# An attention and expert block on eight cores: maxima turned by plain transposes, first-stage work moved between engines, a new work order

**Profile.** How to read it: one execution, slowest core, us unless ns; L and a number is a source line. 1 busy time by engine, 2 the same in 40 slices (tenths; PEclk the granted TensorE clock), 3 DMA queues, 4 the chain that set the end, 5 groups by cost and what they waited for, 6 DMA issues and landing times.

```text
span 157.6 us, 3585 instructions; the slowest of 8 cores (155.0 to 157.6 us)
## 1 busy us (share of the span) xinstructions
PE 147.8 (94%) x1155; PEld 106.8 (68%) x1155; DVE 114.4 (73%) x417; ACT 97.9 (62%) x224; POOL 63.9 (41%) x115
## 2 busy tenths in 40 slices
PE   7998996699999999999999999999999997999992
PEld 2366886595655556566665576557767996999992
DVE  6798979849969889999589869923223378975572
ACT  6847764449876665567666667687865756422320
POOL 7796211299963548530023114325126367200000
PEclk9999999779999999999999999999999999999999
DMA  3675998121200003100000000000000000010001
GB/s 90 149 291 184 239 324 284 61 73 62 69 21 2 8 27 86 33 8 4 10 0 0 8 7 0 0 12 0 2 4 0 2 4 0 0 37 0 0 2 33
DMA packets 5260, 8.42 MB, mean 53 GB/s; under 512 B 618, under 2 KB 4458, under 8 KB 4858
## 3 DMA queue, kind: packets, MB, share of 16 engines
q1 hardware_dynamic: 5098, 7.87, 16.1%
q10 hardware_dynamic: 144, 0.33, 0.8%
HBM read 4.99 MB, written 0.26 MB: 33 GB/s over the span
## 4 chain that ended last, share of the span: by engine, by line
PE 79%; POOL 5%; issue 5%; DVE 4%; DMA 3%; ACT 3%; DVEq 0%; POOLq 0%
PE ps L1381 14%; PE ps L1257 14%; PE ps L1299 13%; PE ps L1319 11%; PE ps L1403 9%; PE ps L1282 3%; DMA xs<-x 3%; PE ps L1209 3%; POOL rs L620 2%; PE ps L1283 2%; PE ps L1143 1%; PE ps L1220 1%; ACT qop L1000 1%; PE ps L1329 1%; PE ps L1180 1%
## 5 line engine op out<-in xcount | busy, mean ns | idle before, releaser
L1078 ACT ACTIVATE probs<-ps 128x512 f32<-128x512 f32 (+1 forms) x80 | 41.5, 555 | 13.1 <-PE ps L1299 12.4
L819 DVE CUSTOM_DVE_ANT_0 unread<-ps,hidden_s 128x512 bf16<-128x512 f32 (+1 forms) x64 | 36.5, 619 | 6.6 <-PE ps L1257 6.3
L1257 PE MATMUL ps<-kop,qop 128*128 128x512 f32 (+1 forms) x96 | 33.6, 400 | 1.8 <-ACT qop L1000 1.4
L1299 PE MATMUL ps<-qop,kop 128*128 128x512 f32 (+1 forms) x80 | 29.8, 403 | 0.3 <-ACT probs L1078 0.2
L675 POOL TENSOR_SCALAR_AFFINE_SELECT probs<-probs 64x256 f32<-64x256 f32 x32 | 12.9, 411 | 36.9 <-ACT probs L1078 36.4
L1257 PEld LDWEIGHTS ps<-kop,qop 128*128 128x128 f32 x96 | 17.2, 192 | 8.9 <-DVE rowmax L819 4.1
L819 DVE CUSTOM_DVE_ANT_0 unread<-ps,hidden_s,first_max 128x256 bf16<-128x256 f32 (+1 forms) x32 | 18.8, 613 | 4.1 <-PE ps L1257 3.8
L1319 PE MATMUL ps<-probs,vop 128*9 128x256 f32 (+3 forms) x384 | 20.1, 327 | 0.0
L1381 PE MATMUL ps<-h_head,w_head 128*128 128x256 f32 x64 | 19.6, 306 | 0.2 <-DVE shared L937 0.2
L1299 PEld LDWEIGHTS ps<-qop,kop 128*128 128x128 f32 x80 | 14.3, 188 | 5.8 <-ACT probs L1078 3.2
L1381 PE MATMUL ps<-h_head,w_rest 128*128 128x256 f32 x64 | 18.0, 282 | 0.0
(11 more groups left out here) (136 smaller groups left out, 246.9 us busy)
## 6 DMA issues: line engine op xcount, KB each, us to landing
w_s<-w SPq DMA_DIRECT2D x3, 1024.0 KB, 10.6
kop<-parts SPq DMA_DIRECT2D x12, 128.0 KB, 2.6
hidden_s<-later_params SPq DMA_DIRECT2D x1, 964.5 KB, 6.9
xs<-x SPq DMA_DIRECT2D x4, 128.0 KB, 4.3
kop<-probs SPq DMA_DIRECT2D x1, 512.0 KB, 7.7
mix_s<-mix_params ACTq DMA_DIRECT2D x1, 323.5 KB, 4.3
qop<-maxrows SPq DMA_DIRECT2D x8, 32.0 KB
yo<-shared SPq DMA_DIRECT2D x4, 64.0 KB, 2.3
```

What stands on the lines that cost most here:

```text
L819: v.tensor_tensor_reduce(out=unread[n % 2][:, 0:end - at], in0=max_b[n % MAX_BANKS][:, 0:end - at], in1=hidden[:, SEQ - W * (t + 1) + at:S ...
L1078: a.activation(probs_of(m)[:, i:i + n, at:at + w], exp_b[e % EXP_BANKS][:, 0:n * w].rearrange("p (i q) -> p i q", i=n), ACT.Exp, scale=SCALE)\
L1257: t_.matmul(max_b[n % MAX_BANKS][:, 0:end - at], queries_of(g, i, slice(t * P, (t + 1) * P)), keys_of(g, i, slice(at, end)), start=True, s ...
L1299: t_.matmul(to, kop[:, g, (j + s) * P:(j + s + 1) * P].bitcast(F32R), qop[:, g, i:i + n, h * HALF + first:(h + 1) * HALF].bitcast(F32R), s ...
```

**Old kernel.**

| | us |
|---|---|
| median of 3 runs | 159.71 (157.96 to 160.47) |
| the profiled execution, its time | 159.34 |
| its span, slowest core (4) | 157.6 |
| spans of all cores | 155.0 to 157.6 |
| TensorE, matmuls busy | 147.8 (94%) |
| VectorE busy | 114.4 (73%) |
| ScalarE busy | 97.9 (62%) |
| GpSimd busy | 63.9 (41%) |

**Task.**

```python
def feature_map(x):
    return jnp.exp(-jnp.square(x) * 0.5)
# first block, on _layernorm(x): H = 16 heads of HD = 8
q = feature_map((x @ Wq + bq).reshape(b, s, H, HD))
k = feature_map((x @ Wk + bk).reshape(b, s, H, HD))
v = (x @ Wv + bv).reshape(b, s, H, HD)
coeff = jnp.sum(q * k, axis=-1, keepdims=True)
x = x + (coeff * v).reshape(b, s, H * HD) @ Wo + bo
# second block, on _layernorm(x)
h = layernorm(x, ln1_scale, ln1_shift)
#   attention: causal, 16 heads of 8
scores = jnp.einsum('bqhd,bkhd->bhqk', q, k)
scores = jnp.where(mask, -jnp.inf, scores)
attn = jax.nn.softmax(scores / np.sqrt(HEAD_DIM), axis=-1)
ctx = jnp.einsum('bhqk,bkhd->bqhd', attn, v)
x1 = xn + ctx @ wo + bo
#   experts: 8, hidden 256, top 2
h = layernorm(x1, ln2_scale, ln2_shift)
topk_scores, topk_idx = jax.lax.top_k(h @ gate_w, 2)
h = jax.nn.silu(h @ w1[e]) * (h @ w2[e]);  out_e = h @ w3[e]
out = x + x1 + sum_e weight[e] * out_e
```

**Patch.** The squared forms are summed by GpSimd instead of VectorE. Of the first two chunks' queries ScalarE places three of four heads instead of two. The two blind memsets go from GpSimd to VectorE. The maxima are no longer split by two products (an fp32 one with the identity, and an fp32r one of the negated maximum, `relief`): VectorE now writes the fp32r head and the rest, and TensorE turns them by a transpose; `relief` and `identr` are gone. The loads of w1 and w2 go from the SyncE queue to ScalarE's queue, behind `signs`; w3 is loaded later, ordered by the scheduler. Many durations of the scheduler's table change, and with them the order on every engine.

```diff
-FILL_FIRST, CHUNK_FIRST = 18.0, 1.0
-EASE = 0.1
+FILL_FIRST, CHUNK_FIRST = 9.0, 1.0
+EASE = 0.0
-PLACED_BY_ACT = (2, 2, 4, 4)
+PLACED_BY_ACT = (3, 3, 4, 4)
...
-    pool("blind", 0, 1.5)
-    pool("ones", 0, 1.1)
+    pool("ones", 0, 0.8)
-    dve("zero_queries", 1, 4.0)
+    dve("zero_queries", 1, 3.2)
+    dve("blind", 0, 1.2)
...
-        dve("square_sum", c, 0.33, ("squares", c), *if_(c >= 2, ("features", c - 2)))
+        pool("square_sum", c, 0.7, ("squares", c), *if_(c >= 2, ("features", c - 2)))
...
-        pe("q_spread", c, 0.6, ...
+        pe("q_spread", c, 0.9, ...
-        act("q_place", c, 0.5 * PLACED_BY_ACT[c], ...
+        act("q_place", c, 0.62 * PLACED_BY_ACT[c], ...
-            dve("q_place_v", c, 0.6 * (HG - PLACED_BY_ACT[c]), ...
+            dve("q_place_v", c, 0.68 * (HG - PLACED_BY_ACT[c]), ...
+    unit("act", "w_loaded", 0, 1.2, 10.0, ("signs", 0))
     for n in range(EXPERTS):
-        act("w_heads", n, 0.55, ("x_loaded", NC - 1), ...
+        act("w_heads", n, 0.55, ("w_loaded", 0), ...
...
+        if h == 1:
+            sp("down_loaded", 0, 0.45, 5.0, ("residual_moved", 0), ("max_placed", NG - 1))
...
-        act("max_spread", c, 0.35, ("maximum", LAST_MAX[c]), *if_(c >= 2, ("turn_max", c - 2)))
-        pe("turn_max", c, 0.4, ("max_spread", c), ...
-        act("max_rows", c, 0.35, ("turn_max", c), ...
+        dve("max_spread", c, 0.25, ("maximum", LAST_MAX[c]), *if_(c >= 2, ("turn_max", c - 2)))
+        pe("turn_max", c, 0.17, ("max_spread", c), ...
+        act("max_rows", c, 0.28, ("turn_max", c), ...
...
-        pool("unseen", n, 0.8, ("exponential", LAST_OF_TILE[m, s]))
+        pool("unseen", n, 0.4, ("exponential", LAST_OF_TILE[m, s]))
-        pe("context", m, 0.3 + HG * sum(w / 2250 for w in widths), ...
+        pe("context", m, 0.1 + HG * sum(w / 2250 for w in widths), ...
-        pe("turn_context", c, 0.25, ("context_out", c))
+        pe("turn_context", c, 0.15, ("context_out", c))
-        pe("project", h, 0.5, ("att_turned", h))
+        pe("project", h, 0.4, ("att_turned", h))
-        pe("gate", h, 0.2, ("z_turned", h))
+        pe("gate", h, 0.36, ("z_turned", h))
-    act("silu_table", 0, 1.5, ...
+    act("silu_table", 0, 2.2, ...
-        pe("down", m, 0.9, ...
+        pe("down", m, 0.82, ...
...
-                        sp.wait_ge(sem("mix_params_loaded"), 16)
-                        sp.wait_ge(sem("later_params_loaded"), 16)
-                        for n, w in enumerate((w1, w2)):
-                            sp.dma_start(w_s[n][:, :, :], w).then_inc(w_in[n], 16)
-                        sp.dma_start(w3_s[:, :, :, :], w3).then_inc(sem("down_loaded"), 16)
+                def down_loaded(_):
+                    sp.dma_start(w3_s[:, :, :, :], w3).then_inc(sem("down_loaded"), 16)
...
-                    g_.tensor_copy(identr[:, :].bitcast(F32R), ident[:, :])
...
+                def square_sum(c):
+                    pool.wait_ge(sem("squares"), c + 1)
+                    if c >= 2:
+                        pool.wait_ge(sem("features"), c - 1)
+                    g_.tensor_tensor(sqs[c % 2], sqa[c % 2], sqb[c % 2], ALU.add).then_inc(sem("square_sum"), 1)
...
-                for some in spread + relief:
+                for some in spread:
                     v.memset(some[:, :, :], 0.0).then_inc(sem("spread_cleared"), 1)
...
+                def blind(_):
+                    v.memset(blind_queries, MASKED).then_inc(sem("blind_made"), 1)
+                    v.memset(blind_keys, 0.0).then_inc(sem("blind_made"), 1)
...
+                def max_spread(c):
+                    g, h = CONTEXTS[c]
+                    parted = sem("max_parted")
+                    dve.wait_ge(sem("maximum"), LAST_MAX[c] + 1)
...
+                    places = spread[c % 2][:, :, :].rearrange("p t (i x) -> p t i x", i=HG)
+                    head, rest = places[:, :, :, 0], places[:, :, :, SHARE]
+                    own_max = rowmax[:, g, :, tiles_of(h)].rearrange("p i t -> p t i")
+                    v.tensor_copy(head.bitcast(F32R), own_max).then_inc(parted, 1)
+                    dve.wait_ge(parted, c + 1)
+                    v.tensor_tensor(rest, own_max, head, ALU.subtract).then_inc(sem("max_spread"), 1)
...
+                def w_loaded(_):
+
+                    act.wait_ge(sem("later_params_loaded"), 16)
+                    for n, w in enumerate((w1, w2)):
+                        a.dma_start(w_s[n][:, :, :], w).then_inc(w_in[n], 16)
...
-                def max_spread(c):
...
-                    a.copy(places(spread)[:, :, :, 0:SHARE + 1:SHARE], own_max.to_broadcast([P, TH, HG, 2]))
-                    a.mul(places(relief)[:, :, :, SHARE:SHARE + 1].bitcast(F32R), own_max, -1.0).then_inc(sem("max_spread"), 1)
...
                 def turn_max(c):
                     pe.wait_ge(sem("max_spread"), c + 1)
-                    if c == 0:
-                        pe.wait_ge(sem("ones"), 1)
                     misc_free(("turn_max", c))
                     for t in range(TH):
-                        to = misc[0:MAX_ROWS, t * P:(t + 1) * P]
-                        t_.matmul(to, spread[c % 2][:, t, 0:MAX_ROWS], ident[:, :], start=t == 0, stop=False)
-                        last = t_.matmul(to, relief[c % 2][:, t, 0:MAX_ROWS].bitcast(F32R), identr[:, :].bitcast(F32R),
-                                         start=False, stop=t == TH - 1)
+                        last = t_.transpose(misc[0:MAX_ROWS, t * P:(t + 1) * P], spread[c % 2][:, t, 0:MAX_ROWS], ident[:, :])
                     last.then_inc(sem("turn_max"), 1)
```

More of the change, by code:

```diff
@@ L163, in work_order @@
         pool("x_bias", c, 0.67, ("x_normal", c))
-        pe("turn", c, 0.3, ("x_normal", c), *if_(c, ("turned", c - 1)))
+        pe("turn", c, 0.22, ("x_normal", c), *if_(c, ("turned", c - 1)))
         act("turned", c, 0.3, ("turn", c), *if_(c >= 2, ("values", c - 2), ("forms", c - 2)))
@@ L180, in work_order @@
         dve("x1_normal", c, 0.52, ("x1_root", c), *if_(c >= 2, ("turn1", c - 2)))
-        pe("turn1", c, 0.3, ("x1_normal", c), *if_(c, ("turned1", c - 1)))
+        pe("turn1", c, 0.22, ("x1_normal", c), *if_(c, ("turned1", c - 1)))
         act("turned1", c, 0.46, ("turn1", c), *if_(c >= 2, ("v", c - 2)))
-        pe("k", c, 0.68, ("turned1", c), *if_(c, ("k_rests", c - 1)))
+        pe("k", c, 0.7, ("turned1", c), *if_(c, ("k_rests", c - 1)))
         pe("v", c, 0.45, ("turned1", c), ("k", c), ("v_out", c - 1) if c else ("values_out", NC - 1))
-        pe("q_spread", c, 0.6, ("k_rests", c), ("signs", 0), *if_(c, ("q_place", c - 1)), *if_(0 < c <= 2, ("q_place_v", c - 1)))
+        pe("q_spread", c, 0.9, ("k_rests", c), ("signs", 0), *if_(c, ("q_place", c - 1)), *if_(0 < c <= 2, ("q_place_v", c - 1)))
         if c == 0:
             act("signs", c, 1.2, ("values_out", 0))
-        act("q_place", c, 0.5 * PLACED_BY_ACT[c], ("q_spread", c), ("zero_queries", 0), ("zero_queries", 1))
+        act("q_place", c, 0.62 * PLACED_BY_ACT[c], ("q_spread", c), ("zero_queries", 0), ("zero_queries", 1))
         if PLACED_BY_ACT[c] < HG:
-            dve("q_place_v", c, 0.6 * (HG - PLACED_BY_ACT[c]), ("q_spread", c), ("zero_queries", 0), ("zero_queries", 1))
+            dve("q_place_v", c, 0.68 * (HG - PLACED_BY_ACT[c]), ("q_spread", c), ("zero_queries", 0), ("zero_queries", 1))
         act("k_heads", c, 0.4, ("k", c))
@@ L196, in work_order @@
        ("zero_queries", 2), ("zero_queries", 3), ("x_loaded", NC - 1))
+    unit("act", "w_loaded", 0, 1.2, 10.0, ("signs", 0))
     for n in range(EXPERTS):
-        act("w_heads", n, 0.55, ("x_loaded", NC - 1), *if_(n == 0, ("v_out", NC - 1)))
+        act("w_heads", n, 0.55, ("w_loaded", 0), *if_(n == 0, ("v_out", NC - 1)))
     for n in range(2 * EXPERTS):
@@ L203, in work_order @@
         for s in range(3):
-            pool("residual", 3 * h + s, 1.2, ("x1_deviation", h))
+            pool("residual", 3 * h + s, 1.11, ("x1_deviation", h))
+        if h == 1:
+            sp("down_loaded", 0, 0.45, 5.0, ("residual_moved", 0), ("max_placed", NG - 1))
         sp("residual_moved", h, 1.8, 2.3, ("residual", 3 * h + 2), ("max_placed", NG - 1))
@@ L213, in work_order @@
     for c, (g, h) in enumerate(CONTEXTS):
-        act("max_spread", c, 0.35, ("maximum", LAST_MAX[c]), *if_(c >= 2, ("turn_max", c - 2)))
-        pe("turn_max", c, 0.4, ("max_spread", c), *if_(c == 0, ("q_place", NC - 1)))
-        act("max_rows", c, 0.35, ("turn_max", c), *if_(c >= 2, ("max_placed", c - 2)))
+        dve("max_spread", c, 0.25, ("maximum", LAST_MAX[c]), *if_(c >= 2, ("turn_max", c - 2)))
+        pe("turn_max", c, 0.17, ("max_spread", c), *if_(c == 0, ("q_place", NC - 1)))
+        act("max_rows", c, 0.28, ("turn_max", c), *if_(c >= 2, ("max_placed", c - 2)))
         sp("max_placed", c, 0.45, 2.2, ("max_rows", c))
@@ L224, in work_order @@
     for n, (m, s) in enumerate(MASKS):
-        pool("unseen", n, 0.8, ("exponential", LAST_OF_TILE[m, s]))
```

(42 more changed lines are left out.)

**Predicted.** The prediction took TensorE to set the time from about 47 us to the end. From 159.7 us it took off 6.2 for TensorE's removed work and added 1 for VectorE's gaps: 154.5 us, range 151.5 to 158.3.

**After the run.** New time over old: 0.9877, so faster.

The changed kernel took 157.19 us (median of 14 runs, 156.33 to 158.08 but for one disturbed run that the comparison leaves out) against 159.48 us before: a ratio of 0.9877, 95% interval 0.9852 to 0.9903. By the ratio it is 1.2% or 2.0 us faster (2.3 us by the two medians). The forecast was 154.5 us.

What follows compares the result with a forecast made beforehand.

Steps and rivals of the forecast that it cites:

- TensorE's work: Turn of the maxima: transposes replacing products save 4.7 us for six contexts, some 1.5 us for the first two, 6.2 at most.
- VectorE has the room: VectorE can take two small operations more for each context; new gaps behind the maxima may give about 1 us back.
- Before 47 us the changes nearly cancel: Early stage: moved memsets, square sums and head placing, gains against losses, taken as 0 us together.
- The later weights, taken as free: Later loading of weights, claimed to cost 0 us.
- The stated way to a slower kernel: First maxima wait some 5 us behind VectorE's memsets and ScalarE's placing, later stalls of 3 us: 162 us; slower given 0.05.

**Why the prediction was wrong: the transposes gave what was summed, VectorE's part was mis-sized.**

**The main cause.** The change gained about 2 us (157.2 against 159.5 us, a ratio of 0.988) where 5 us were forecast, because moving the split of the maxima from ScalarE to VectorE takes back most of what the transposes give. With the transposes alone, split on ScalarE and order untouched, the kernel took 153.7 us, 0.959 of before; with the split on VectorE too, in the same order and with GpSimd's subtractions of weight heads held back until the first two splits were done, 158.0 us. That is 4.3 us (3.4 us between undisturbed cores, those whose TensorE clock did not fall) for sixteen operations of some 0.2 us. This pair of runs has the order of the kernel before; the changed kernel with its split put back on ScalarE was not run, so in its own order the same price is inferred.

**TensorE's work, forecast at up to 6.2 us: right.** The forecast took the turn's share of the chain (1.0 us for each context) less that of the context turn, two transposes as well (0.2 us). Measured with nothing else changed in order or engine: a ratio of 0.959, which is 6.5 us of 159.5 us (5.7 us by the medians of that comparison, 159.4 and 153.7 us; 5.4 us between undisturbed cores). In the changed kernel putting the products back cost 5.2 us (162.4 us). Its chain of waits from 47 us on holds 1.9% of 109.3 us, 2.1 us or 0.26 us each, for eight turns by transposes, near the 0.2 us forecast.

**"VectorE has the room", priced at 1 us: the step that failed.** It measured 3.4 to 4.3 us. The forecast read 17 of 20 busy microseconds as room. They were room only as long as TensorE had its long turns to do. From 30 us to the last scores VectorE was busy for 56.9 of 66.8 us before (85%); with the transposes alone it was 56.4 of 62.2 us (91%); with the split on VectorE it was 59.5 of 65.2 us, again 91%. VectorE's extra 3.1 us stand in the time of the stretch as 3.0 us. Score products wait for a bank that a maximum frees: the waits of their weight loads for maxima grew from 6.4 us with the transposes alone to 10.2 us with the split on VectorE, and VectorE's time without work stayed at 5.8 and 5.7 us. That these last microseconds are gaps which the two engines, each in the order of its own queue, make for each other is my reading; what is shown, in this pair of runs, is that the added work lengthened the stretch one for one.

**"Before 47 us the changes nearly cancel": wrong in the trace, but without a price of its own.** The first exponents came 3.1 us later than before (48.2 against 45.1 us on undisturbed cores). The two memsets moved to VectorE stood ahead of its statistics, as forecast, and the first matmul of the first chunk started 1.4 us later; putting them back on GpSimd brought the first exponents 0.8 us forward on the best core and the time to 156.6 us, not clearly apart. Putting the square sums back on VectorE (157.4 us), or placing two heads each on ScalarE and VectorE again (157.7 us), brought nothing. The later weights, taken as free, were not tried by themselves. The late exponents did not set the end: with the turn alone changed and GpSimd held back they began at 44.6 us, and the last scores fell at 95.2 us just as in the changed kernel, since the changed order had put 34 instead of 29 score products ahead of the first exponents. VectorE was busy for 59.5 and 59.6 us of that stretch in the two kernels. That its total of maxima and splits, and not the start of the exponents, set the point in the changed kernel too fits this, but no run isolates it: there the waits of the score products' weight loads for maxima were 5.3 us, not 10.2.

**The stated way to a slower kernel** named VectorE's memsets, ScalarE's placing and stalls from the new order. The first two were small, as the two runs above show; TensorE was idle for 2.3 us in all from 30 us to the last scores, so no stall of 3 us came from the new order there. The loss came from the engine that was said to have room.

**GpSimd.** Without the new order the change could have been a loss: with the split on VectorE in the old order, one copy of 8 elements lasted 4.54 us beside GpSimd's subtractions and the kernel took 162.9 us, 2% above before. In the changed kernel the same two operations took 0.64 and 0.65 us for the first context and 0.17 to 0.18 us elsewhere. What the new order and durations are worth by themselves was not isolated: the changed kernel is 0.8 us faster than the kernel with the turn alone changed and GpSimd held back (157.2 against 158.0 us), with intervals that overlap (0.9852 to 0.9903 and 0.9828 to 0.9953).

**What to carry to other kernels.**

An engine's share of busy time says how much room it has at the present pace. When a change shortens the work of the bound engine, divide the second engine's busy time by the new, shorter stretch before giving it more: here 85% became 91%, and the 3.1 us added there made the stretch 3.0 us longer. Where a change both removes work and moves a part of it, run the removal alone: it was worth about 6 us, the bundle about 2.

**What the runs showed of the hardware.**

A tiny copy on VectorE between SBUF tensors (128x8, a cast from fp32 to fp32r) took 0.17 us alone and up to 4.54 us beside a run of eight subtractions of GpSimd of about 0.7 us each; in the changed kernel, beside a longer run of the same kind, it took 0.64 us. When GpSimd's subtractions were held back until it was done, it was back at 0.17 us. The Trainium skill, page "SBUF — State Buffer", section "Who interferes with whom", says that VectorE and GpSimd share one pair of ports, which an instruction holds whole while the other blocks, and that copies and casts are among the VectorE operations that can take it. The trace agrees in that the copy was held up beside GpSimd; 4.54 us is the length of more than six subtractions, so the wait did not end with the one that was running. Why it was long in one kernel and short in the other was not tried.

TensorE's clock fell to its lower level (1.2 of 2.4 GHz, a granted clock of 0.50) after idle time: in the run with the 4.54 us copy TensorE stood idle from 40.3 to 45.3 us on core 2 and was granted 0.56 of full speed on average from 45 to 51 us. The seven cores with a copy of 3.4 to 4.5 us were granted 0.50 to 0.72 in that stretch; the eighth, whose longest split operation took 0.65 us, was granted 1.00. So the stall cost more than its length: on core 2 the first exponents came at 50.8 us, 6.2 us later than with GpSimd held back (44.6 us), of which TensorE's idle time was 5.1 us.
